# Opening load of a convolution kernel: sixteen groups on four group semaphores, without a loop

**Profile.** How to read it: one execution, slowest core, us unless ns; L and a number is a source line. 1 busy time by engine, 2 the same in 40 slices (tenths; PEclk the granted TensorE clock), 3 DMA queues, 4 the chain that set the end, 5 groups by cost and what they waited for, 6 DMA issues and landing times.

```text
span 2996.4 us, 63268 instructions
## 1 busy us (share of the span) xinstructions
PE 2882.7 (96%) x12386; PEld 2327.7 (78%) x12386; DVE 1994.3 (67%) x3260; ACT 1774.9 (59%) x2769; POOL 456.2 (15%) x2779
## 2 busy tenths in 40 slices
PE   0699999999999999999999999999999999999999
PEld 0588887878788787887878788787887878788887
DVE  6767667676766767667676676767667676676533
ACT  0466666666666666666666666666666656666665
POOL 0111111111111111111111111111111111111111
PEclk9999999999999999999999999999999999999999
DMA  9676777777777677777777777777777777777433
GB/s 256 192 221 211 220 220 211 220 211 219 218 211 220 210 220 212 219 220 211 220 212 219 220 212 220 211 219 212 220 219 214 216 214 217 219 214 220 145 95 93
DMA packets 349452, 625.71 MB, mean 209 GB/s; under 512 B 44176, under 2 KB 44192, under 8 KB 349440
## 3 DMA queue, kind: packets, MB, share of 16 engines
q1 hardware_dynamic: 343264, 615.16, 69.0%
q10 hardware_dynamic: 4896, 8.92, 1.1%
q0 software_dynamic: 1280, 1.50, 0.2%
HBM read 356.97 MB, written 268.44 MB: 209 GB/s over the span
## 4 chain that ended last, share of the span: by engine, by line
PE 79%; SPq 12%; issue 4%; DMA 3%; DVE 2%; ACT 0%; DVEq 0%; POOL 0%; POOLq 0%; ACTq 0%
PE acc L325 78%; SPq L207 5%; SPq L189 5%; DMA tiles<-x_dram 3%; DVE x_lo L436 1%; SPq L167 1%; DVE stats L443 1%; SPq L229 0%; SPq L206 0%; ACT x_hi L359 0%; SPq L222 0%; PE small L304 0%; PE small L305 0%; SPq L223 0%; ACT results L368 0%
## 5 line engine op out<-in xcount | busy, mean ns | idle before, releaser
L325 PE MATMUL acc<-x_hi,w_hi 128*128 128x512 f32 x4080 | 1616.2, 396 | 4.2 <-DVE w_lo L516 4.2
L325 PE MATMUL acc<-x_lo,w_hi 128*128 128x512 f32 x4080 | 1618.2, 397 | 0.0
L325 PE MATMUL acc<-x_hi,w_lo 128*128 128x512 f32 x4080 | 1609.1, 394 | 0.0
L368 ACT ACTIVATE results<-acc,numbers 128x512 f32<-128x512 f32 x1360 | 938.3, 690 | 1123.7 <-PE acc L325 1104.0
L443 DVE BATCH_NORM_STATS2 stats<-tiles (+2 forms) x1360 | 934.8, 692 | 685.8 <-DMA tiles<-x_dram 676.8
L436 DVE SCALAR_TENSOR_TENSOR x_lo<-tiles,numbers,x_hi 128x512 fp32r<-128x512 f32 x1360 | 1008.6, 742 | 262.9 <-ACT x_hi L359 160.9
L359 ACT ACTIVATE x_hi<-tiles,numbers 128x512 fp32r (+1 forms) x1360 | 970.3, 714 | 9.7 <-DVE numbers L470 9.7
L325 PEld LDWEIGHTS acc<-x_hi,w_lo 128*128 128x128 f32 x4080 | 770.8, 189 | 184.6
L325 PEld LDWEIGHTS acc<-x_hi,w_hi 128*128 128x128 f32 x4080 | 770.6, 189 | 182.9 <-issue 4.3
L325 PEld LDWEIGHTS acc<-x_lo,w_hi 128*128 128x128 f32 x4080 | 768.2, 188 | 181.7
L273 POOL CAST x_lo<-x_lo 128x2 fp32r<-128x2 f32 x1360 | 261.1, 192 | 2421.8 <-DVE x_lo L436 2421.8
(11 more groups left out here) (53 smaller groups left out, 127.5 us busy)
## 6 DMA issues: line engine op xcount, KB each, us to landing
tiles<-x_dram SPq DMA_DIRECT2D x1326, 256.0 KB, 4.0
out_dram<-results SPq DMA_DIRECT2D x1360, 192.0 KB, 3.5
tiles<-x_dram ACTq DMA_DIRECT2D x34, 256.0 KB, 5.0
out_dram<-results POOLq DMA_DIRECT2D x32, 32.0 KB, 3.3
results<-selections_dram POOLq DMA_DIRECT2D x1, 216.0 KB, 5.6
consts<-constants_dram POOLq DMA_DIRECT2D x1, 195.0 KB, 4.4
results<-expert_rows_dram POOLq DMA_DIRECT2D x1, 27.0 KB, 6.2
results<-bias_dram POOLq DMA_DIRECT2D x1, 0.1 KB, 6.4
```

What stands on the lines that cost most here:

```text
L325: mm = pe.matmul(acc[:, i, :], w[:, k, :], part[:, i, k:k + W], start=k == 0 and w is w_hi and part is x_hi, stop=k == KW - 1 and part is ...
L368: act.activation(results[:, i], acc[:, i, :], ACT.Identity, bias=out_bias[:, 0:1]).then_inc(y_ready, 1)
```

**Timings so far.**

- median of 3 runs: 2999.64 us (2996.94 to 3002.01)
- span of the profiled execution: 2996.4 us
- TensorE matmul busy: 2882.7 us (96%)
- VectorE busy: 1994.3 us (67%)
- ScalarE busy: 1774.9 us (59%)
- transfer engines, SyncE's queue (q1): 615.16 MB, 69.0%
- transfer engines, ScalarE's queue (q10): 8.92 MB, 1.1%
- longest single wait of TensorE: 79.3 us, for the mean of sample 0

**Task.**

```python
def conv(x, w_experts, bias, fc_w, fc_b):          # x already group-normalised
    routing = softmax(x.mean(axis=(2, 3)) @ fc_w.T + fc_b, axis=1)
    kernels = einsum('bn,noihw->boihw', routing, w_experts)
    xp = pad(x, 1 on each side of H and W, mode='reflect')
    return conv_one_kernel_per_sample(xp, kernels) + bias
out = x + conv(group_norm(x, G=8), ...)
```

**Patch.** The first 16 groups of sample 0 get four semaphores, `bulk_loaded[g % 4]`, each counting the five transfers of a group. SyncE issues the even groups, ScalarE the odd ones, written out instead of looped; a group's transfers wait only for the group four before it. The 17th group keeps one semaphore for each tile, as have all later loads, whose counts are lowered by 16. VectorE waits for a whole group before its five `bn_stats`.

```diff
+BULK_SEMS = 4
...
+        BULK = GROUPS - 1
+        bulk_loaded = [sem(f"bulk_loaded{m}") for m in range(BULK_SEMS)]
...
-        def first_loads(eng, places):
-
-            for i in places:
-                load(eng, 0, 0, i)
-            with eng.Fori(1, GROUPS) as g:
-                at, src = ring_start(eng, g), first_row(eng, g, "load_at")
-                for i in places:
-                    eng.wait_ge(x_loaded[i], 16 * g)
-                    load(eng, at, src, i)
+        def first_loads(eng, queue):
+
+            for g in range(queue, BULK, 2):
+                m, used = g % BULK_SEMS, g // BULK_SEMS
+                if used > 0:
+                    eng.wait_ge(bulk_loaded[m], 16 * GROUP * used)
+                for i in range(GROUP):
+                    eng.dma_start(slot(g * GROUP * W, i), dram_rows(x, (g * GROUP + i) * STEP, ROWS)
+                                  ).then_inc(bulk_loaded[m], 16)
+            for i in range(queue, GROUP, 2):
+                load(eng, BULK * GROUP * W, BULK * GROUP * STEP, i)
...
-            first_loads(sp, range(0, GROUP, 2))
+            first_loads(sp, 0)
 
             for i in range(GROUP):
-                sp.wait_ge(x_loaded[i], 16 * GROUPS)
+                sp.wait_ge(x_loaded[i], 16)
                 load(sp, GROUPS * GROUP * W, C * H, i)
...
-                loaded = held(sp, "loaded_count", (g + RING_GROUPS) * 16, 16 * ALL_GROUPS)
+                loaded = held(sp, "loaded_count", (g + RING_GROUPS - BULK) * 16, 16 * ALL_GROUPS)
...
-            first_loads(act, range(1, GROUP, 2))
+            first_loads(act, 1)
...
-            def tile_stats(g, j, at, i):
-
-                dve.wait_ge(x_loaded[i], 16 * (g + 1))
+            def tile_stats(g, j, at, i, bulk=False):
+
+                if not bulk:
+                    dve.wait_ge(x_loaded[i], 16 * (g + 1 - BULK))
...
-            with dve.Fori(0, GROUPS - 1) as g:
-                at = ring_start(dve, g)
-                for i in range(GROUP):
-                    tile_stats(g, g, at, i)
+            with dve.Fori(0, BULK // BULK_SEMS) as q:
+                for m in range(BULK_SEMS):
+                    g = q * BULK_SEMS + m
+                    at = ring_start(dve, g)
+                    dve.wait_ge(bulk_loaded[m], 16 * GROUP * (q + 1))
+                    for i in range(GROUP):
+                        tile_stats(g, g, at, i, bulk=True)
```

More of the change, by code:

```diff
@@ L41, in conv_kernel @@
     assert C * ROWS == P and TILES * STEP + 2 == H and GROUPS * GROUP == TILES and GROUPS + 1 == RING_GROUPS
-    assert 2 * KW * P <= W * 2 and 0 < AHEAD < GROUP
+    assert 2 * KW * P <= W * 2 and 0 < AHEAD < GROUP and (GROUPS - 1) % BULK_SEMS == 0
     with ExitStack() as ctx:
```

**Outcome.** The edit hardly moved the run time (-0.48%).

| | before | the change |
|---|---|---|
| median, timed together | 2999.82 us (2996.94 to 3002.01, 4 runs) | 2983.86 us (2978.25 to 2989.64, 4 runs) |
| ratio | | 0.9952, 95% interval [0.9938, 0.9966] |
| median, timed a second time on another occasion | 2997.62 us (2993.21 to 3003.75, 13 runs) | 2992.28 us (2977.05 to 2996.06, 10 runs) |
| ratio, second time | | 0.9976, 95% interval [0.9963, 0.9990] |
| span of the first profiled execution | 2996.4 us | 2976.6 us |

The kernel is faster, by 0.5% in the first timing and by 0.2% in the second, and its times are more spread. In the first profile 19.8 us are gone: 5.6 us before the first convolution and 14.2 us behind it, where I had expected nothing to change.

The account below looks back on a forecast made before the run. TensorE, unbroken from about 102 us, bounds the kernel; sample 0's statistics set its start. Loading some 3.5 us faster against 6.2 us of tiles left instead of 0.7 was taken as half a microsecond later: 3000.3 us, between 2996 and 3005.

Parts of the forecast that it names:

- a stretch that the change does not touch: TensorE's work after the convolutions start at about 102 us, claimed to stay the same, so only the start could move.
- without a break: TensorE from about 102 us on, claimed to run at full granted clock and busy in nearly every slice of the page.
- The forecast for the opening: Sample 0's load: faster transfer against coarser waiting by VectorE, claimed to net to a start half a microsecond later.
- the early tiles' aggregation: VectorE aggregating sample 0's 80 tiles (2.31 us); the tiles' end was to move from 87.0 to about 88.7 us, queues level.
- ten tiles: Groups 14 and 15 finishing almost together, leaving VectorE 6.2 us of work at about 0.62 us each, against 0.7 us before.
- The gain from the gaps: Opening load without gaps: 264 to about 275 GB/s, bringing the end of group 15 forward by some 3.5 us.
- The rival for slower: Opening load: rate unraised, queues level, early tiles 5 us late, perhaps 7 with slower setup: 3006 us; slower had chance 0.13.

**Why the prediction was wrong.**

I forecast 3000.3 us, between 2996 and 3005 us; the change measured 2983.86 us, and 2992.28 us when timed again.

**The step that failed** is the conclusion that the time is the moment at which the convolutions start plus a stretch that the change does not touch. That stretch fell from 2894.5 to 2880.3 us. TensorE "without a break" held only for the first 125 us that I had looked at: over the whole run of the kernel before it waits 13.8 us in 14 waits, about 1 us at almost every sample end, for the next sample's statistics. A page that shows TensorE 9 tenths busy in each slice cannot show 1 us in 180.

**The main cause of the gain** is SyncE's long loop. It issues a group's loads and stores in a turn of 10.47 us, while TensorE consumes a group in 10.50 us. Each sample end puts SyncE 2.8 us behind, and with 0.03 us a turn it recovers next to nothing before the next one: 16 such turns and the long one at the sample end (about 13.2 us) make 180.8 us, where TensorE without waits needs 179.7 us for a sample. Loads come late, VectorE's statistics wait for them, and TensorE waits for the statistics. In the change a turn takes 10.39 us, SyncE recovers about 1 us in a sample, and the waits are gone. The diff does this by accident, through what SyncE's program holds ahead of the loop. That this is enough is shown: the kernel before with nothing but 29 idle instructions ahead of that loop had a turn of 10.18 us, no such wait, and took 2982.4 us against 2997.6 us (ratio 0.9945 [0.9929, 0.9962]). With the change's lower semaphore counts alone the turn stayed at 10.46 us and the time at 2998.2 us; with the change's opening and the old counts it was 10.36 us, and there were no such waits. Between the ends, one extra instruction in the change's loop made the turn 10.42 us and brought 6.5 us of waits back. Why one place gives a shorter turn than another was not found: the change and the kernel before with the 29 idle instructions have the same number of instructions ahead of the loop, and turns of 10.39 and 10.18 us.

**The forecast for the opening** came near for some executions and missed others. I had expected that the change closes gaps of the load, which brings its rate from 264 to about 275 GB/s, and that the early tiles' aggregation then comes 1.7 us later than before if the two queues ran level. They do run level, and ten tiles cost 6.03 us where I had said 6.2. The gain from the gaps was mis-sized: I scaled the rate from a share of 0.96 to one of 1.00, though a gap-free load reads 1.06 or 1.07 in all profiles (which would have made about 291 GB/s), and 80 us at 264 GB/s are 3.2 us less at 275, not 3.5. More than that, the gaps were those of one execution: two other profiles with the old opening show none. And the rate at full use was no constant: the profiles of kernels with the new opening show 312, 319, 274, 259 and 255 GB/s between 60 and 70 us, with starts at 96.3, 96.0, 105.2, 108.6 and 110.1 us; 319 and 259 GB/s were measured on the same chip. The old opening started at 101.9, 98.0 and 100.3 us in three profiles, at 277, 276 and 268 GB/s. On average that is 3.2 us later with the new opening, not earlier; at like rates (274 and 276 GB/s) it is 7.1 us later, in one profile of each. So the first profile's 5.6 us are the better end of a wide spread, and it would be wrong to read the gain as that of 20 transfers under way (four groups of five). The timed runs do not separate the openings: on one chip the kernel before with the idle instructions and the change with 35 idle instructions ahead of its loop took 2982.4 and 2982.9 us, the change itself 2992.3 us. What sets the rate in an execution was not found, nor whether the depth of the queue plays a part in it. That the spread of the timed runs comes from the opening is likely, since the profiled executions without waits at the sample ends agree in what follows the start (2880.3 to 2881.3 us), but runs without a profile do not show it.

**The rival for slower** that I named, an unraised rate with level queues and a start some 5 to 7 us later, did occur in single executions (starts at 105.2 to 110.1 us, 3.3 to 8.2 us behind the 101.9 us of before). It was outweighed by the 14 us behind the start.

**What to carry to other kernels.**

Before saying that a change acts on one stage alone, read the busiest engine's waits over the whole run, and compare the turn of each loop that issues transfers with the time its consumer needs: a loop that takes 10.47 us where its consumer takes 10.50 us cannot make up a delay, and an edit elsewhere in its program can tip it. Count the one long turn of a period as well as the usual ones. When a gain turns up outside the edited stage, move the loop without any other edit before crediting the edit. Profile a kernel whose times scatter more than once: here two executions of the same program started 9 us apart.

**What the runs showed of the hardware.**

- The same loop of 40 instructions on SyncE took 10.18 us a turn in one program and 10.47 us in another that differs only by 29 instructions executed once ahead of it; at the same place of two programs it took 10.18 and 10.39 us. Part of the difference is a single late store: in the kernel before a step from a load to its store takes 0.99 us (1019.32 to 1020.31 us) where 0.84 us is usual; the step from the last store of a turn to the next load took 2.07 to 2.26 us in the programs with this loop. The Trainium skill, "Runtime: NRT & Kernel Launch", section on instruction fetch mechanics, says that a taken branch can wait for the fetch of its target when that lies outside the present window of instructions; no record here shows such fetches, and the loop's branch goes back only 40 instructions, so the reason stays open.
- With the transfer engines at 1.06 or 1.07 of their time, the same opening moved 255 to 319 GB/s between 60 and 70 us in different executions, and the old opening, where it ran without gaps, 276 and 268 GB/s.
